# A transposed copy of the solved diagonal blocks, written by GpSimd, and a reordered end of the layer

### What does this kernel compute?

```python
def step(state, inp):                      # delta rule, 16 key heads, 2 value heads each
    qt, kt, vt, gt, bt = inp
    state = state * jnp.exp(gt)[..., None, None]
    pred = jnp.einsum('bhk,bhkv->bhv', kt, state)
    delta = (vt - pred) * bt[..., None]
    state = state + kt[..., None] * delta[..., None, :]
    out = jnp.einsum('bhk,bhkv->bhv', qt, state)
    return (state, out)
...
h = silu(x @ w_gate) * (x @ w_up)          # feed-forward, 1024 tokens, 256 -> 1024 -> 256
h_sparse = _sparsify_2to4(h)               # keep the two largest of each four
x = x + h_sparse @ w_down
```

### Which lines change?

GpSimd, after solving the diagonal blocks, also writes them transposed (`lane_wT`); they go through DRAM of their own into T0, a tile cleared once. `first_t` is gone: the first level multiplies by T0 directly, and ScalarE copies T0 to T after that product. The loads of W come after those of T0 in SyncE's queue. At the end of the layer the weights of the projection and of the feed-forward block are loaded during the attention, the layer norm stands in the projection's instruction block, and the feed-forward loop has another order. The tile `late` is gone (T is used in its place) and `junk` is bf16.

```diff
-G_STEPS = [11, 12]
+G_STEPS = [10, 11]
...
+        T0 = sb("T_diag", [P, NG, B, P])
+        lane_wT = lane_n
...
-        late = [sb(f"YT{g}", [P, B, P]) for g in range(HV, NG)]
-        U, O, Y, YT = T, E, AT, T[:HV] + late
+        U, O, Y, YT = T, E, AT, T
...
+                sp.wait_ge(lane_turned, m + 1)
+                reach(sp, t0_in, 16 * BLOCKS * m)
+                sp.dma_start(wT_dram, lane_wT[:].rearrange("p t s -> p (t s)")).then_inc(wT_out, 16)
+                sp.wait_ge(t0_clear, 1)
+                reach(sp, t0_ready, NG * m)
+                sp.wait_ge(wT_out, 16 * (m + 1))
+                for k in range(BLOCKS):
+                    rows = slice(k * SUB, (k + 1) * SUB)
+                    lane = k * NG * B
+                    sp.dma_start(T0[rows, :, :, rows],
+                                 wT_dram[lane:lane + NG * B].rearrange("(g b) (t s) -> t g b s", b=B, s=SUB)).then_inc(t0_in, 16)
...
-            def first_t(n, g):
-
-                pe.wait_ge(w0_in, 16 * BLOCKS * (n + 1))
-                reach(pe, yT_ready[g], n)
-                ps = v3(bank[g])
-                for b in range(B):
-                    last = nc.tensor.transpose(ps[:, b, :], W[:, g, b, :], ident)
-                last.then_inc(g_full[g], 1)
...
                 if level == FIRST_LEVEL:
-                    pe.wait_ge(t0_ready, n * NG + g + 1)
+                    pe.wait_ge(t0_in, 16 * BLOCKS * (n + 1))
+                    reach(pe, yT_ready[g], n)
...
-                                                halves(T[g][:, b, :], 1 << level)[:, :, 0, :], start=True, stop=True)
+                                                halves(T0[:, g, b, :], 1 << level)[:, :, 0, :], start=True, stop=True)
...
-                for g in range(NG):
-                    first_t(n, g)
                 gates_z(n, par, 0)
                 for g in range(NG):
                     level_x(n, par, g, 4)
...
             def keep_t(n, g):
-                act.wait_ge(g_full[g], n * G_STEPS[g // HV] + T0_STEP)
-                nc.scalar.copy(T[g][:], v3(bank[g])).then_inc(t0_ready, 1)
+                act.wait_ge(g_full[g], n * G_STEPS[g // HV] + X_STEP(FIRST_LEVEL))
+                nc.scalar.copy(T[g][:], T0[:, g]).then_inc(t0_ready, 1)
...
                 if level == FIRST_LEVEL:
+                    dve.wait_ge(t0_ready, n * NG + g + 1)
...
+                pool.wait_ge(lane_done, m + 1)
+                reach(pool, wT_out, 16 * m)
+                nc.gpsimd.tensor_copy(lane_wT[:], lane_w[:].rearrange("p s t -> p t s")).then_inc(lane_turned, 1)
...
+            nc.gpsimd.memset(T0[:], 0.0).then_inc(t0_clear, 1)
```

The end of the layer (the loads of Wp, bp, w_gate and w_up now stand in the attention's SyncE program, that of w_down in the projection's):

```diff
+                norm.tensor(pe)
...
-            expand(0)
-            for t in range(NT):
+            gate(0)
+            up(0)
+            for t in range(NT + 1):
                 if t + 1 < NT:
-                    expand(t + 1)
-                turn(t)
-                contract(t)
+                    gate(t + 1)
+                if t > 0:
+                    turn(t - 1)
+                if t + 1 < NT:
+                    up(t + 1)
+                if t > 0:
+                    contract(t - 1)
...
-            for t in range(NT):
+            for t in range(NT + 1):
                 if t + 1 < NT:
                     gate(t + 1)
+                if t > 0:
+                    keep_turned(t - 1)
+                if t + 1 < NT:
                     size(t + 1)
-                keep_turned(t)
...
-                if t > 0:
-                    add(t - 1)
+                if t > 1:
+                    add(t - 2)
+            add(NT - 2)
             add(NT - 1)
```

More of the change, by code:

```diff
@@ L278, in phase_delta_rule @@
         S0 = [sb(f"S0_{h}", [P, B, P]) for h in range(HV)]
-        junk = sb("junk", [P, B, P])
+        junk = sb("junk", [P, B, P], BF16)
         ss = [sb(f"ss{g}", [P, B]) for g in range(NG)]
         rr = [sb(f"rr{g}", [P, B]) for g in range(NG)]
-        late = [sb(f"YT{g}", [P, B, P]) for g in range(HV, NG)]
-        U, O, Y, YT = T, E, AT, T[:HV] + late
-        n_dram, w_dram = lane_dram
+        U, O, Y, YT = T, E, AT, T
+        n_dram, w_dram, wT_dram = lane_dram
         bank = [ctx.enter_context(nc.psum_tensor(f"bank{g}", [P, 512], F32)) for g in range(NG)]
@@ L303, in phase_delta_rule @@
         w_out, w0_in, t0_ready = sem("w_out"), sem("w0_in"), sem("t0_ready")
+        lane_turned, wT_out, t0_in, t0_clear = sem("lane_turned"), sem("wT_out"), sem("t0_in"), sem("t0_clear")
         w_clear = [sem(f"w_clear{g}") for g in range(NG)]
@@ L328, in X_STEP, with TW_STEP @@
         def X_STEP(level):
+            return 1 + 2 * (level - FIRST_LEVEL)
+        def TW_STEP(level):
             return 2 + 2 * (level - FIRST_LEVEL)
[L331 to L336, removed]
+        KS_STEP, QS_STEP = 7, 8
+        U_STEP, O_STEP, S_STEP, YT_STEP = [7, 9], [8, 10], 9, [10, 11]
         def turned_w(n, g, level):
@@ L531, in level_tw @@
                 pe.wait_ge(x_ready[g], n * LATER + level - FIRST_LEVEL + 1)
+                if level == FIRST_LEVEL:
+                    pe.wait_ge(w0_in, 16 * BLOCKS * (n + 1))
                 if level > FIRST_LEVEL:
@@ L1260, in _ @@
             each_head(body)
+F = 1024
+FC = F // P
+FH = F // 512
 CTX = 1601
@@ L1811, in load_head, with phase_attention @@
     sp.dma_start(K[0:KR], k_dram[h * KR:(h + 1) * KR, :]).then_inc(done, 16)
-def phase_attention(nc, sem, consts, Q3T, sq_all, Vq, K0, k0_in, k_dram, att):
+def phase_attention(nc, sem, consts, Q3T, sq_all, Vq, K0, k0_in, weights, loaded, k_dram, att, dram):
     with ExitStack() as ctx:
@@ L1926, in _ @@
             load_head(sp, K[1], k_dram, 1, head_in[1])
+            wp, bp, wg, wu = weights
+            wp_in, wg_in, wu_in = loaded
+            sp.dma_start(wp[:], dram["Wp"].rearrange("(k p) n -> p k n", p=P)).then_inc(wp_in, 16)
+            sp.dma_start(bp[:], dram["bp"].partition_broadcast(P)).then_inc(wp_in, 16)
+            sp.dma_start(wg[:], dram["w_gate"].rearrange("(k p) n -> p k n", p=P)).then_inc(wg_in, 16)
+            sp.dma_start(wu[:], dram["w_up"].rearrange("(k p) n -> p k n", p=P)).then_inc(wu_in, 16)
             sp.wait_ge(const_ready, 1)
@@ L2112, in _, with phase_project_and_feed @@
             nc.vector.tensor_tensor(heads, heads, total[:].unsqueeze(3).broadcast_to([P, NH, NT, HD]), ALU.mult)
-F = 1024
-FC = F // P
-FH = F // 512
 GRP = 4
-def phase_project_and_feed(nc, sem, x_sb, consts, att, sv_col, dram):
+def phase_project_and_feed(nc, sem, x_sb, consts, att, sv_col, weights, loaded, dram):
     with ExitStack() as ctx:
@@ L2127, in phase_project_and_feed @@
         ident = consts[:, C_IDENT:C_IDENT + P]
-        wp = sb("wp", [P, KD, D])
-        bp = sb("bp", [P, D])
+        wp, bp, wg, wu = weights
+        wp_in, wg_in, wu_in = loaded
+        wd = sb("wd", [P, FC, D])
+        wd_in = sem("wd_in")
         attT = [sb(f"attT{i}", [P, KD, P]) for i in range(2)]
-        wp_in, at_full, attT_ready = sem("wp_in"), sem("p_at_full"), sem("attT_ready")
+        at_full, attT_ready = sem("p_at_full"), sem("attT_ready")
         bp_added = sem("bp_added")
         y_full, y_step = sem("y_full"), sem("y_step")
+        xnT = sb("xn3T", [P, KD, TOK])
         with ExitStack() as inner:
+            norm = Norm(nc, inner, sem, "ln3", x_sb, ident)
             at_ps = [inner.enter_context(nc.psum_tensor(f"at_ps{i}", [P, 2 * KD, P], F32)) for i in range(2)]
@@ L2140, in _ @@
             def _(sp):
-                sp.dma_start(wp[:], dram["Wp"].rearrange("(k p) n -> p k n", p=P)).then_inc(wp_in, 16)
-                sp.dma_start(bp[:], dram["bp"].partition_broadcast(P)).then_inc(wp_in, 16)
+                sp.dma_start(wd[:], dram["w_down"].rearrange("(k p) n -> p k n", p=P)).then_inc(wd_in, 16)
             @block.tensor
@@ L2178, in _ @@
                     last.then_inc(attT_ready, 1)
+                norm.scalar(act, xnT)
             @block.vector
@@ L2188, in _ @@
                     nc.vector.tensor_tensor(x_sb[:, t, :], x_sb[:, t, :], y_ps[t % 2][:, 0:D], ALU.add).then_inc(y_step, 1)
[L2190 to L2213, removed]
+                dve.wait_ge(y_step, NT)
                 norm.vector(dve)
@@ L2246, in _, with expand, gate, up @@
             pe.wait_ge(wd_in, 16)
-            def expand(t):
-                for w, ps, full, read in ((wg, g_ps, g_full, sg_ready), (wu, u_ps, u_full, h_ready)):
-                    for f in range(FH):
-                        if t > 0:
[L2252 to L2256, removed]
+            def expand(t, w, ps, full, read):
+                for f in range(FH):
+                    if t > 0:
+                        pe.wait_ge(read, FH * (t - 1) + f + 1)
+                    for k in range(KD):
+                        last = nc.tensor.matmul(ps[f][:], xnT[:, k, t * P:(t + 1) * P],
+                                                w[:, k, f * 512:(f + 1) * 512], start=(k == 0), stop=(k == KD - 1))
+                    last.then_inc(full, 1)
+            def gate(t):
```

(11 more changed lines are left out.)

### What did one profiled run look like?

One profiled execution on the slowest core, in us unless ns is written; L12 is line 12 of the kernel. 1 busy time (PEld: TensorE's weight loads), 2 busy tenths in 40 slices (PEclk: granted clock), 3 DMA queues, 4 the chain that ended last, 5 costly groups with the idle time before them and its releaser, 6 DMA issues. The chain is left out here.

```text
span 2702.5 us, 57236 instructions
## 1 busy us (share of the span) xinstructions
PE 2459.4 (91%) x21361; PEld 1675.6 (62%) x21552; DVE 2198.8 (81%) x4491; ACT 1924.6 (71%) x4347; POOL 656.7 (24%) x965
## 2 busy tenths in 40 slices
PE   5899999999999999998896999999999999999777
PEld 3788887888888887887552444444444444444444
DVE  5577777776777777766798999999999999999666
ACT  4566555565566555553686999999999999999722
POOL 2445544344445444342264000000000000000000
PEclk8999999999999999999997999999999999999889
DMA  2011111000001111000253999999999999999610
GB/s 54 15 23 24 24 25 25 21 23 13 22 22 24 24 25 25 21 11 16 71 127 71 193 199 203 200 203 201 200 198 198 198 200 202 199 198 202 144 51 12
DMA packets 926283, 263.88 MB, mean 98 GB/s; under 512 B 882484, under 2 KB 920120, under 8 KB 925240
## 3 DMA queue, kind: packets, MB, share of 16 engines
q1 hardware_dynamic: 926008, 260.21, 47.2%
HBM read 43.72 MB, written 15.08 MB: 22 GB/s over the span
## 5 line engine op out<-in xcount | busy, mean ns | idle before, releaser
L2054 DVE TENSOR_REDUCE gmax<-a_ps 128x1 f32<-128x512 f32 (+1 forms) x1664 | 1003.6, 662 | 11.4 <-PE a_ps L1946 5.3
L2024 ACT ACTIVATE prob<-e_ps,bias,sq_all 128x1024 int16<-128x1024 f32 (+1 forms) x896 | 981.3, 1096 | 37.5 <-PE e_ps L1956 37.1
L1956 PE MATMUL e_ps<-K,Q3T 128*128 128x512 bf16 (+1 forms) x1601 | 483.3, 374 | 88.3 <-ACT prob L2024 59.3
L1946 PE MATMUL a_ps<-K,Q3T 128*128 128x512 bf16 (+1 forms) x1536 | 510.4, 373 | 18.6 <-DVE ln L2083 15.9
L919 DVE SCALAR_TENSOR_TENSOR conv<-raw,cw,conv 128x1024 f32<-128x1024 f32 x192 | 283.7, 1479 | 58.7 <-ACT conv L745 56.8
L1956 PEld LDWEIGHTS e_ps<-K,Q3T 128*128 128x128 bf16 x1664 | 125.9, 97 | 287.4 <-ACT prob L2024 236.0
L1972 PEld LDWEIGHTS o_ps<-Vq,pT 128*128 128x128 f16 (+1 forms) x6528 | 227.4, 96 | 90.9 <-DMA pT<-prob 14.5
L1946 PEld LDWEIGHTS a_ps<-K,Q3T 128*128 128x128 bf16 x1664 | 151.5, 97 | 158.5 <-DVE gmax L2054 37.5
L437 PE MATMUL pj<-xnT,wk 128*128 128x512 f32 x512 | 237.8, 604 | 1.1 <-PEq L75 0.9
L1972 PE MATMUL o_ps<-Vq,pT 128*128 128x16 bf16 (+1 forms) x6528 | 232.5, 170 | 6.8 <-DMA pT<-prob 5.6
L744 ACT COPY raw<-pj 128x512 f32<-128x512 f32 x128 | 74.8, 584 | 212.1 <-PE pj L437 212.1
(11 more groups left out here) (254 smaller groups left out, 4526.2 us busy)
## 6 DMA issues: line engine op xcount, KB each, us to landing
wk<-in_L_attn_W_qkvz SPq DMA_DIRECT2D x16, 768.0 KB, 4.4
K<-k_parts SPq DMA_DIRECT2D x16, 600.4 KB, 6.9
k_parts<-k3T SPq DMA_DIRECT2D x25, 384.0 KB, 4.1
cx<-in_ctx SPq DMA_DIRECT2D x25, 256.0 KB, 4.1
pT<-prob SPq DMA_TRANSPOSE x384, 3.9
wo<-in_L_attn_W_out SPq DMA_DIRECT2D x16, 256.0 KB, 2.7
lane_n_dram<-NT SPq DMA_DIRECT2D x256, 8.0 KB, 1.5
lane_n<-lane_n_dram SPq DMA_DIRECT2D x16, 128.0 KB, 2.0
```

The source lines that it names most:

```text
L1946: nc.tensor.matmul(a_ps[(i % UNITS + k) % ARING][:, 0:ga(k).stop - ga(k).start], Q3T[:, which(j, i), t * P:(t + 1) * P], K[hp][:, ga(k)], ...
L1956: last = nc.tensor.matmul(e_ps[(i + k) % 2][:, s - lo:e - lo], Q3T[:, which(j, i), t * P:(t + 1) * P], K[hp][:, s:e], start=True, stop=True)
L2024: nc.scalar.activation(prob[parity(i)][:, ge(k)], e_ps[(i + k) % 2][:, 0:ge(k).stop - ge(k).start], ACT.Exp, bias=bias[parity(i)][:, 0:1], ...
L2054: nc.vector.tensor_reduce(gmax[parity(i)][:, k:k + 1], a_ps[(i % UNITS + k) % ARING][:, 0:ga(k).stop - ga(k).start], AX_X, ALU.max).then_i ...
```

### What were the times without the change?

| | |
|---|---|
| time, median of 3 runs | 2703.42 us (2701.25 to 2709.82) |
| time of the profiled execution | 2704.27 us, span 2702.5 us |
| PE busy, whole span | 2459.4 us (91%) |
| PE busy, 100 to 1150 us (delta rule) | 1032.02 of 1050 us, granted clock 1.00 |
| PE busy, 2560 to 2703 us (end of the layer) | 110.79 of 143 us, granted clock 0.90 |
| DVE, ACT, POOL busy, 100 to 1150 us | 761.25, 609.30, 478.70 us |

### What was expected?

TensorE, nearly always busy in the delta rule, sets the time there by its order of work. Terms 22 - 2 + 2 - 25 gave about -3 us; with a few us added for clock loss, 2704 us, range 2686 to 2742.

### What happened to the run time?

Run time went up by 2.6%.

The changed kernel takes 2777.61 us (median of 4 runs, 2769.3 to 2791.15); the kernel before took 2706.62 us in the same comparison. The ratio is 1.0259, with a 95% interval of 1.0219 to 1.0299: slower, by about 71 us.

What follows compares the result with a forecast made beforehand.

Steps and rivals of the forecast that it cites:

- The removed turns give 1.74 us a head: Delta rule: taking away the 16 turns at L492, which hold TensorE from 545.44 to 547.18 us, saves 1.74 us a head.
- The copies hold the Silu up, TensorE idles about 3.1 us, and this alone makes a head 1.45 us longer: Delta rule: ScalarE's later copies to T delay kT's Silu; TensorE idles about 3.1 us; +22 us over 15 heads.
- The end of the layer gives 25 us: Feed-forward loop -19 us, its hT wait covered (tile 13.47 to about 11.46); earlier weights and merged norm -6.
- I add a few us for heads where that happens: Delta rule: after the new 3.1 us idle, turns may run at twice their time in some heads; a few us added.
- slow case: Clock at half after the new idle in most heads: 2 us or more for each of 15 heads, near 2735 us.
- Start, +2 us: Start of the kernel: clearing T0 and the longer way of the first blocks add about 2 us.

### Why was the prediction wrong?

The forecast was 2704 us, within a range of 2686 to 2742, and no clear change; the kernel takes 2777.61 us, 2.6% slower.

**The main cause, outright.** The copies of the first blocks to T wait, after the change, for the first level's products, and ScalarE has them ahead of the table load and the Silu that makes kT for the next head. TensorE, which is 98% busy in the delta rule, has the turns of kT next and waits 3.17 us for it in 14 of 15 heads, 1.76 us in the first. After that wait its granted clock is 0.50, where it was 1.00 before, for 3.4 to 13 us. A head takes 82.1 us on average where it took 76.2: over 15 heads +88.5 us. With those copies put behind the Silu, and all else of the change kept, the kernel took 2672.38 us, 1.5% faster than the kernel before. With 16 useless turns put into the wait, and the copies left where they are, the clock stayed full and it took 2711.51 us: the ratio to the kernel before fell from 1.0259 to 1.0003.

Step by step:

- *The removed turns give 1.74 us a head.* Right: with the copies behind the Silu a head took 74.85 us, 1.34 less than 76.19, and a new wait of 0.38 us accounts for the rest.
- *The copies hold the Silu up, TensorE idles about 3.1 us, and this alone makes a head 1.45 us longer.* Right: the wait is 3.17 us, and 1.48 us a head remain with the clock kept full. The Trainium skill, "PSUM — Partial Sum Buffer", section "Engine vs sequencer instructions", calls ScalarE's queue strictly first in, first out; by that rule the copies had to delay what stands behind them, and the trace agrees: the table load starts 0.01 us after the last copy.
- *The end of the layer gives 25 us.* About right: the stretch from the projection on is 29.1 us shorter in the profile of the changed kernel and 24.0 in that of the kernel before with the new end alone, which took 2685.47 us against 2712.74. The attention ahead of it was 6.0 us longer in the changed kernel; the forecast put that at nothing, and its cause stays open.
- *"I add a few us for heads where that happens", for the loss of clock.* This is the step that failed. The few us were about 4 in all (2704 less the 2700 of the rest); the term measured 4.35 us a head, 61 us over the 14 heads behind the first, the largest of the sum. The forecast had the evidence before it: in the feed-forward block of before, a wait of 3.35 us was followed by 8 turns in 1.97 us, twice the usual time. It weighed a fall of the clock as something that some heads might meet, and its slow case gave it 2 us or more a head and 2735 us. The fall came in every head; and it didn't end with the turns of kT behind the wait (8 turns in 1.81 us for 1.04) but went on through the next 32 products (6.93 us for 3.68), all of it work that sets the time here.
- *Start, +2 us.* Measured +1.4 us to the first decay product. But the first head grew by 6.9 us, 5.5 more than the 1.45 of the forecast: there the clock had already fallen behind a wait of 1.97 us for the transfer of the blocks (the 32 products after it took 6.79 us), and the 32 products behind the wait for kT still took 6.93 us.

Without the few us for the clock the forecast's sum was a change of -3 us. The clock's 61 us in 14 heads, the first head's 5.5 and the attention's 6.0 come to it, and the end and the start gave 4.7 us more than forecast: about +65 us, and the profiled span grew by 65.0 (2702.5 to 2767.5). The medians are 71 us apart, as the profiled execution of the changed kernel was the shortest of its four.

### What carries over to other kernels?

When a wait of an in-order engine is moved to a later event, list what stands behind it on that engine, and who waits for that; here four copies off the critical path stopped a Silu on it, and moving them behind it turned a loss of 2.6% into a gain of 1.5%. A new wait of some microseconds on a TensorE that was busy till then is to be priced with the slow clock behind it, which in this kernel cost three times as much (4.35 us) as the wait less the turns taken away (1.48 us). A few useless turns in the gap show in one run which share is the clock's.

### What did the runs show of the hardware that was not expected?

The same wait had different prices. All heads after the first have the same 3.17 us wait for kT (at L470, its turns), after the same work. The table of the changed kernel by stretches of 11 us from the start of L470, in three heads one after the other:

```profile
838.01:849.01 11.00, 11.00 (x52) 11.00 (x53) 3.58 (x10) 4.78 (x20) 0.14 (x1) 0.50 0.01 1
921.66:932.66 11.00, 10.99 (x52) 11.00 (x53) 3.60 (x10) 4.78 (x20) 0.16 (x1) 0.50 0.01 1
1004.56:1015.56 11.00, 11.00 (x82) 10.92 (x83) 3.60 (x10) 6.80 (x25) 0.15 (x1) 0.84 0.01 1
```

These heads took 83.65, 82.91 and 79.22 us, and the three lengths come again in this order from head to head. So the length of the wait doesn't fix the price; the third head had 3.5 us at half clock (a mean of 0.84 over 11 us), the others at least the whole 11. Over stretches of 14 us, at whose end the clock is back in all three:

```profile
838.01:852.01 14.00, 14.00 (x70) 14.00 (x71) 3.58 (x10) 6.01 (x24) 0.14 (x1) 0.54 0.00 1
921.66:935.66 14.00, 13.99 (x77) 13.95 (x78) 3.60 (x10) 6.46 (x25) 0.16 (x1) 0.60 0.01 1
1004.56:1018.56 14.00, 14.00 (x144) 13.39 (x144) 4.18 (x12) 9.46 (x30) 2.16 (x5) 0.88 0.01 2
```

The clock missing from 1.00 is worth 6.4, 5.6 and 1.7 of the 14 us. The heads were 6.0, 5.2 and 1.6 us longer than the 77.67 us with the gap filled: TensorE was busy throughout, and nearly all that the clock took was lost.

Nor does it fix whether the clock falls. Before the first head's solve TensorE waits for a transfer. The timelines of the kernel before and of the one with the Silu ahead of the copies:

```profile
88.25 1.97 PE L492 MATMUL bank<-consts,W 128*128 128x128 f32 x16 [2.73 <-DMA W<-lane_w_dram]
```

```profile
88.93 6.82 PE L508 MATMUL bank<-T_diag,NT 128*128 128x64 f32 x32 [2.12 <-DMA T_diag<-lane_wT_dram]
```

After 2.73 us of waiting the turns ran at full clock; after 2.12 us the products, 3.68 us long elsewhere, took 6.82. The first head of the kernel with the Silu ahead took 80.95 us, 6.1 longer than its others (74.85) and 4.6 longer than that of before. What decides whether a wait of this length is followed by a fall isn't shown by these runs.
